# Graph network: node inputs loaded once into a kept tile, and tile clears of the heads layer placed ahead of its wait for weights

**Trace summary.** The page is one execution under the profiler, slowest core; times in us unless marked ns, Lnnn a source line. Parts: engine busy times, 40 slices in busy tenths (PEclk is TensorE's granted clock), DMA queues, the critical chain, the costliest instruction groups (busy, mean ns, idle before and its releaser), DMA issues. The chain is left out here.

```text
span 8763.3 us, 120063 instructions
## 1 busy us (share of the span) xinstructions
PE 4776.6 (55%) x23534; PEld 4307.6 (49%) x23534; DVE 6694.7 (76%) x12205; ACT 4432.6 (51%) x11726; POOL 6337.4 (72%) x6675
## 2 busy tenths in 40 slices
PE   4777777777645555555545555555554444444444
PEld 4666666666444444444444444444444444444444
DVE  5888888888577777777767777777776777777777
ACT  4777777777444444444434444444443444444443
POOL 4777777777077777777767777777776777777776
PEclk8666666666655555555555555555555555555555
DMA  2222222222122222222212222222221222222221
GB/s 84 58 58 56 58 58 57 57 58 58 62 32 32 32 32 32 32 32 32 32 28 32 32 32 32 32 32 32 32 32 30 35 35 35 35 35 35 35 35 31
DMA packets 576413, 351.59 MB, mean 40 GB/s; under 512 B 451762, under 2 KB 452658, under 8 KB 576244
## 3 DMA queue, kind: packets, MB, share of 16 engines
q0 software_dynamic: 212992, 229.61, 17.3%
q1 hardware_dynamic: 362527, 118.16, 6.0%
q10 hardware_dynamic: 850, 3.37, 0.1%
HBM read 322.82 MB, written 27.76 MB: 40 GB/s over the span
## 5 line engine op out<-in xcount | busy, mean ns | idle before, releaser
L1616 POOL DMA_INDIRECT plain_rows_in<-table,plain_idx x4992 | 4727.0, 947 | 1523.9 <-issue 1523.6
L1864 PE MATMUL plain_ps_sums<-plain_rows_in,plain_prob 128*128 x10080 | 2298.3, 413 | 0.3 <-ACT plain_prob L1822 0.3
L1864 PEld LDWEIGHTS plain_ps_sums<-plain_rows_in,plain_prob 128*128 128x128 f32 x10080 | 2233.5, 330 | 27.4 <-ACT plain_prob L1822 0.9
L1032 POOL DMA_INDIRECT heads_rows_in<-h_in,heads_idx x1664 | 1596.7, 960 | 608.7 <-issue 526.1
L1822 ACT ACTIVATE plain_prob<-plain_prob 128x2048 f32<-128x2048 f32 x312 | 595.7, 1909 | 1970.6 <-DVE plain_prob L1748 1970.6
L1886 PE MATMUL plain_ps_max<-ident,plain_column_max 128*128 128x128 f32 x312 | 148.1, 475 | 1806.4 <-DVE plain_column_max L1728 1806.4
L1813 ACT ACTIVATE plain_ps_score<-plain_mask,plain_rows_in 128x128 f32<-128x128 f32 x3744 | 1110.9, 350 | 0.0
L1886 PEld LDWEIGHTS plain_ps_max<-ident,plain_column_max 128*128 128x128 f32 x312 | 56.7, 182 | 1898.2 <-DVE plain_column_max L1728 1898.2
L1748 DVE TENSOR_TENSOR plain_prob<-plain_prob,plain_ps_max 128x2048 f32<-128x2048 f32 x312 | 713.8, 2288 | 267.2 <-PE plain_ps_max L1891 267.2
L1670 DVE SCALAR_TENSOR_TENSOR plain_mask<-plain_mask,plain_ps_er 128x2048 f32<-128x2048 f32 x315 | 720.6, 2288 | 190.8 <-PE plain_ps_er L1839 190.6
L1813 ACT ACTIVATE plain_score_sb<-plain_mask,plain_rows_in 128x128 f32<-128x128 f32 x1248 | 398.5, 390 | 905.0 <-DMA plain_rows_in<-table,plain_idx 905.0
(11 more groups left out here) (250 smaller groups left out, 8601.3 us busy)
## 6 DMA issues: line engine op xcount, KB each, us to landing
plain_rows_in<-table,plain_idx POOLq DMA_INDIRECT x4992
heads_edges<-in_edge_attr SPq DMA_DIRECT2D x108, 512.0 KB
heads_rows_in<-h_in,heads_idx POOLq DMA_INDIRECT x1664
plain_own<-table SPq DMA_DIRECT2D x324, 33.5 KB
table<-plain_out_sb SPq DMA_DIRECT2D x208, 33.5 KB
plain_idx<-in_src SPq DMA_DIRECT2D x324, 8.0 KB
plain_dst_ids<-in_dst SPq DMA_DIRECT2D x324, 8.0 KB
plain_unit_par<-unit_floats SPq DMA_DIRECT2D x324, 1.0 KB
```

Source lines behind the costliest of these rows:

```text
L1032: gp.indirect_dma_start(rows_in[h][:, t, :], None, table[:, :], bass.IndirectOffsetOnAxis(ap=idx[h][:, t:t + 1], axis=0)).then_inc(gathere ...
L1616: gp.indirect_dma_start(rows_in[h][:, t, :], None, table[:, :], bass.IndirectOffsetOnAxis(ap=idx[h][:, t:t + 1], axis=0)).then_inc(gathere ...
L1864: ins = te.matmul(sums[h % 2], prob[h % 2][:, t, :], rows, start=t == 0, stop=t == Q - 1)
```

**Starting point.**

| What | Before |
|---|---|
| time, median of 3 runs (lowest to highest) | 8762.79 us (8760.98 to 8764.06) |
| time of the profiled execution | 8765.0 us |
| its span | 8763.3 us |
| heads layer, first gather to last one's start | 92.0 to 2216.1 us |
| busy in the span: TensorE, VectorE, ScalarE, GpSimd | 4776.6, 6694.7, 4432.6, 6337.4 us |

**Reference program.**

```python
h = jnp.maximum(_layernorm(x, axis=-1), 0.0)               # node phase
x = x + _L0_gnn_ref(h, edge_attr_64, W, attn_l, attn_r, gamma, beta, src, dst)   # heads layer; batch norm, relu
h = jnp.maximum(_layernorm(x, axis=-1), 0.0)               # middle phase, with the addition above
x = x + _L1_gnn_ref(h, edge_index, W1, a1s, a1d, b1, W2, a2s, a2d, b2, W3, a3s, a3d, b3)   # three plain layers

# the heads layer, 12500 nodes, 212500 edges sorted by dst, 2 heads of 64:
h_edge = ((atom[src] + bond) @ W).reshape(-1, H, D)
el = jnp.einsum('ehd,hd->eh', h_edge, attn_l)
er = jnp.einsum('nhd,hd->nh', (atom @ W).reshape(-1, H, D), attn_r)
s = leaky_relu(el + er[dst])
alpha = softmax of s over the edges of each dst
h = segment_sum(h_edge * alpha[..., None], dst).mean(axis=1)
```

**Patch.** The node phase loads x, chunk by chunk, into the tile of the middle phase (mid_x, made before that phase now) and writes the centred values into its own tile n0_x; it no longer centres in place. The load of mid_x at the start of the heads layer and ScalarE's wait for it at its end are gone. In the heads layer VectorE first clears its tiles, localizes unit 0 and builds its one-hot; its wait for the weights and the making of `pair_w` come after these, and TensorE waits for `pair_w` only ahead of the scores.

```diff
     def centre(self, c):
...
-        x = n.xs[:, n.cols(c), :]
+        x = n.x_nodes[:, n.cols(c), :]
         ve.wait_ge(n.loaded[c], 16)
         self.step(ve.tensor_reduce(mean, x, AX.X, ALU.add))
-        self.step(ve.scalar_tensor_tensor(x, bcast(mean, 2, D), -1.0 / D, x, ALU.mult, ALU.add), n.centred)
+        self.step(ve.scalar_tensor_tensor(n.xs[:, n.cols(c), :], bcast(mean, 2, D), -1.0 / D, x,
+                                          ALU.mult, ALU.add), n.centred)
...
     def load_chunk(self, sp, c):
-        sp.dma_start(self.xs[:, self.cols(c), :], self.x.rearrange("(p b) d -> p b d", p=ROWS)[:, self.cols(c), :]
-                     ).then_inc(self.loaded[c], 16)
+        sp.dma_start(self.x_nodes[:, self.cols(c), :],
+                     self.x.rearrange("(p b) d -> p b d", p=ROWS)[:, self.cols(c), :]).then_inc(self.loaded[c], 16)
...
-    def load_x(self, ac, loaded):
-
-        ac.dma_start(self.x_nodes[:, :, :], self.x.rearrange("(p b) d -> p b d", p=ROWS)).then_inc(loaded, 16)
-        return 16
...
                 for h in range(RING):
                     ve.sem_inc(rows_taken[h], 1)
-                ve.wait_ge(w_loaded, 5 * 16)
-                step = own_steps(ve, w_made)
-                step(ve.tensor_tensor(al[:, :], al[:, :], w_cols[:, :], ALU.mult))
-                step(ve.tensor_reduce(wl[:, :], al[:, :].rearrange("p (h d) -> p h d", h=heads), AX.X, ALU.add))
-                step(ve.memset(pair_w[:, :], 0.0))
-                step(ve.tensor_copy(pair_w[0:D, 0:heads], wl[0:D, :]))
-                step(ve.tensor_copy(pair_w[D:P, heads:2 * heads], wl[D:P, :]))
-
                 step = own_steps(ve, state_set)
                 step(ve.memset(acc_in[:, :], 0.0))
...
                 localize(0, 0)
                 build_onehot(0, 0)
+                ve.wait_ge(w_loaded, 5 * 16)
+                step = own_steps(ve, w_made)
+                step(ve.tensor_tensor(al[:, :], al[:, :], w_cols[:, :], ALU.mult))
+                step(ve.tensor_reduce(wl[:, :], al[:, :].rearrange("p (h d) -> p h d", h=heads), AX.X, ALU.add))
+                step(ve.memset(pair_w[:, :], 0.0))
+                step(ve.tensor_copy(pair_w[0:D, 0:heads], wl[0:D, :]))
+                step(ve.tensor_copy(pair_w[D:P, heads:2 * heads], wl[D:P, :]))
...
-                x_count = middle.load_x(ac, x_loaded)
                 ac.sem_inc(weights_made, 1)
...
-                ac.wait_ge(x_loaded, x_count)
...
                 te.wait_ge(state_set, 10)
-                te.wait_ge(w_made, 5)
                 turn_pairs(0, 0, 0)
                 turn_onehot(0, 0, range(CHUNKS))
+                te.wait_ge(w_made, 5)
                 score_pairs(0)
```

More of the change, by code:

```diff
@@ L391, with __init__ @@
 class FirstNodes:
-    def __init__(self, nc, con, ctx, x, attn_l, attn_r, w, table, heads):
+    def __init__(self, nc, con, ctx, x, x_nodes, attn_l, attn_r, w, table, heads):
         def sb(name, shape, dt=F32):
@@ L407, in __init__ @@
         self.width = 2 * heads
+        self.x_nodes = x_nodes
         self.xs, self.sq = sb("n0_x", [ROWS, nb, D]), sb("n0_sq", [ROWS, nb, D])
@@ L903, in heads_layer @@
         w_loaded, w_made, state_set = sem("w_loaded"), sem("w_made"), sem("state_set")
-        middle_loaded, x_loaded = sem("middle_loaded"), sem("x_loaded")
+        middle_loaded = sem("middle_loaded")
         chain = sem("chain")
@@ L1920, in graph_network @@
         con.pads = [t[n_nodes:rows, :] for t in [h_in, x_mid] + tables]
+        middle = MiddleNodes(nc, con, ctx, x, gamma, beta, w1, a1s, a1d)
         list_units(nc, con, dst, unit_ints, unit_floats, n_nodes, n_edges,
-                   lambda phase: FirstNodes(nc, con, phase, x, attn_l, attn_r, w0, h_in, 2))
+                   lambda phase: FirstNodes(nc, con, phase, x, middle.x_nodes, attn_l, attn_r, w0, h_in, 2))
         con.end_phase()
-        middle = MiddleNodes(nc, con, ctx, x, gamma, beta, w1, a1s, a1d)
         heads_layer(nc, con, "heads", units, src, dst, h_in, h_heads, middle, edge_attr, attn_l, w0)
```

**After the run.** Run time stayed within half a per cent, down by 0.32%.

| What | Before | After |
|---|---|---|
| time, median (lowest to highest) | 8761.25 us (8760.50 to 8764.06, 8 runs) | 8733.56 us (8732.26 to 8736.49, 8 runs) |
| profiled execution's own time, its span | 8765.0, 8763.3 us | 8733.21, 8731.5 us |
| first gather's start | 92.0 us | 91.8 us |
| unit 0's rows taken by VectorE | 139.97 us | 113.27 us |
| last unit's rows taken | 2249.6 us | 2223.1 us |

The changed kernel takes 0.9968 of the time of before (95% interval 0.9959 to 0.9978): 27.7 us less, by the medians.

A forecast was written before the change was run, and what follows sets the result against it. The prediction took the compute chain of VectorE, ScalarE and TensorE to end the heads layer, so that unit 0's take decides: 8762.8 - 26 + 1 = 8738 us, range 8732 to 8748.

The forecast's parts named there:

- the compute chain: Heads layer: VectorE, ScalarE and TensorE together, at 20.48 us a unit, end the layer, not GpSimd's gathers.
- unit 0 would be taken near 114 us: Start of heads layer: gathers end at 111.8, about 2 us for landing, so VectorE takes unit 0 26 us earlier.
- 1 us is given back: Heads layer: the chain sits right behind the gathers, so a late gather stops it now and then, costing 1 us.
- a pace of 20.29 us: Heads layer: GpSimd issues the 103 units behind unit 0 from 127.03 to about 2217.0, 20.29 us a unit.
- their 15.2 us of idle: Heads layer: if gathers end the layer, only GpSimd's idle after unit 0's gathers goes, 15.2 us, giving 8747.6 us.
- the strongest way to slower: Heads layer: each unit waits some 0.5 us for rows, 52 us against 26 gained, 8789 us; slower by over 0.2%: 0.04.
- centring into another tile: Node phase: writing centred values to another tile costs the same as in place; the middle phase finds x in SBUF either way.
- The sum of 8738: Whole kernel: 8762.8 us before, less 26 for the earlier unit 0, plus 1 given back, makes 8738 us.

The follow-up runs named there:

- the new order alone: Kernel before with only VectorE's wait for the weights and making of pair_w moved behind clears and unit 0's one-hot, mid_x transfer kept: 8756.76 us, ratio 0.9990.

**Why the prediction was right, and where it was off.**

The main cause: unit 0's rows are taken at 113.27 us in place of 139.97, and the heads layer's 104 units follow at the unchanged pace of 20.48 us, so that the layer, and everything behind it, ends 26.5 us earlier. The kernel takes 27.7 us less. What had held unit 0 up is where the 3,125 KB transfer of x was issued: at 89.9 us, ahead of unit 0's parameters, edge features and weights. The last weights took 27.0 us from issue to landing beside it, and 3.4 us without it. With the same transfer issued by GpSimd behind its last gather instead, and the new order, nothing is lost: 8735.34 us, against 8735.20 for the changed kernel in the same comparison.

The Trainium skill states, on the page "DMA: Bandwidth & Descriptors" under "Issuing engines are not separate DMA queues", that DMAs started by ScalarE, SyncE or GpSimd all end up on the same 16 DMA engines and interleave. The traces agree: a transfer issued by ScalarE delayed SyncE's weights by 23.6 us (27.0 against 3.4), and, issued at 105.9 us, it delayed the landing of GpSimd's gathers by some 9 us (11.0 against 1.7).

Point by point:

- That the compute chain and not GpSimd ends the layer: right. The prediction read it from the 32.6 us between the last gather's end and the last take. With GpSimd left alone and VectorE held back by ten more clears, unit 0 was taken at 130.00 and 18.4 of the 27.7 us were gone.
- That unit 0 would be taken near 114 us, with the weights there by 98 to 100 and all but the gathers ready by 108: right. It was 113.27, with the weights in use at 99.45 and the scores copied at 107.10. From the last gather's end to the take it was 1.66 us where 2 were assumed.
- That 1 us is given back, because late gathers would stop the chain now and then: this step failed. VectorE waited for gathered rows at unit 0 alone. The reading behind it, that GpSimd issues units at a pace of 20.29 us, mixed two stretches. Left free, GpSimd needs 20.17 us a unit (units 1 to 40 before), against the chain's 20.48, so it gains 0.3 us on the chain with every unit. After the change the distance from a unit's last gather to its take is 2.75 us at unit 1, never less behind it, 14.6 at unit 40 and 32.5 at the last. Before, it began at 14.1 us at unit 1, reached 32.2 at unit 60 and stayed between 32 and 35: from unit 64 to 103 GpSimd's pace is 20.49 us, the chain's. From there on it had to wait now and then for its indices, which the program loads only behind edge features that wait for the chain.
- That, if the gathers and not the chain ended the layer, only their 15.2 us of idle would go, for 8747.6 us: not what happened, though the idle did go. With the new order alone the idle stayed at 15.3 us, unit 0 was taken 8.3 us earlier, and the kernel still took 10.2 us less.
- That the strongest way to slower was each unit waiting some 0.5 us for its rows: no unit behind the first waited for them at all.
- That centring into another tile, and x in SBUF for the middle phase, would cost nothing: right. The heads layer's first gather starts at 91.8 us against 92.0, so the node phase is not longer, and the first plain layer's gathers start 28.0 us earlier, so the middle phase is not longer either.

The sum of 8738 was 4.4 us above the measured 8733.6. 1 us of it is the give-back that did not come, 0.7 the earlier take, and 1.5 that before itself had a median of 8761.25 when both were timed and not 8762.79. The last 1.2 us isn't accounted for; it is less than the runs of one kernel scatter.

Of the two parts of the change, keeping x carries most: alone it brought 22.9 us, the new order alone 10.2, both together 27.7. They overlap, since both bring unit 0's scores forward, and with both it's the gathers that come last, at 113.27.

**What to carry to other kernels.**

When two engines run a long loop side by side, compare their distance from unit to unit: the one that falls further behind sets the pace, and the layer ends a fixed time behind its first unit, however small that engine's visible waits are. A bulk load issued at the head of such a loop is paid for by every small load that unit 0 needs; it may stand behind the last gather, where here it was free, or be dropped, and the two were equal. Taking one wait away shows the next that the same transfer held up, so price a seam by all that lands beside the transfer, not by its largest wait.

**What the runs showed of the hardware.**

A large transfer can hold small ones of another queue until it is itself nearly or wholly done. The wait for the weights, whose last piece of 64 KB was issued 6 us behind the 3,125 KB of x, ended 27.0 us after that issue, and 3.4 us after it where x was kept. The large transfer's packets ran from 90.9 to 119.0 us, and the weights were there at 122.97. In the new order alone, where the transfer stood at 90.23, unit 0's edge features of 512 KB, issued at 91.53, were waited for until 122.27. The DMA engines were not full meanwhile: from 100 to 110 us their mean busy share was 0.44 before. What in them holds the small transfers up isn't shown by any run.

GpSimd's wait for indices shows in the timeline of before, with the columns as above, at the start of unit 72:

```profile
1559.60 0.34 SPq L940 DMA_DIRECT2D heads_idx<-in_src  x1
...
1561.96 0.94 POOL L1032 DMA_INDIRECT heads_rows_in<-h_in,heads_idx  x1 [1.66 <-DMA heads_idx<-in_src]
```

The indices are issued at 1559.60 and the gather starts 2.36 us later. At unit 4 they had been issued 20.1 us ahead. So one and the same engine is free up to unit 63 and held by the chain behind it, and a mean over the loop tells neither.
